# Three convolution steps and two output pieces move to other steps of a recurrence loop in a fused four-layer kernel

## The chip, the cores and the metric

The kernel runs on one core of one Trainium2 chip. The metric is the device time of one execution in microseconds. Before the change it was 4611.55 us, the median of 3 runs (4604.72 to 4618.95). The profile shown is of one execution of 4618.95 us.

A core has five engines that run their own instruction lists and meet through semaphores: TensorE (PE, matmuls; PEld is its weight loads), VectorE (DVE), ScalarE (ACT), GpSimd (POOL) and SyncE (SP, which here only starts loads).

## The reference, cut to what matters

The program computes eight blocks one after the other on a residual stream of 2 x 1024 x 256 floats. The change is in the seventh, a gated delta rule with a short causal convolution ahead of it:

```python
# q, k, v, z, b, a: projections of the normalised stream; 32 heads of 64
mixed = lax.conv_general_dilated(mixed, conv_w, (1,), [(K_CONV - 1, 0)], ...)   # 4 taps, per channel
g = -jnp.exp(A_log) * jax.nn.softplus(a + dt_bias)
beta = jax.nn.sigmoid(b)
q = _l2norm(q) * DK ** (-0.5)
k = _l2norm(k)

def step(Sstate, xs):
    q_t, k_t, v_t, g_t, b_t = xs
    Sstate = Sstate * jnp.exp(g_t)[..., None, None]
    kv = jnp.einsum('bhk,bhkv->bhv', k_t, Sstate)
    delta = (v_t - kv) * b_t[..., None]
    Sstate = Sstate + k_t[..., :, None] * delta[..., None, :]
    o_t = jnp.einsum('bhk,bhkv->bhv', q_t, Sstate)
    return (Sstate, o_t)

o = o * lax.rsqrt(var + EPS) * norm_weight * jax.nn.sigmoid(z)
return o.reshape(Bsz, Sl, VDIM) @ w_out.T          # added to the residual
```

## The kernel before, in words

`heads3` does this block. It cuts the work into 32 units, each one pair of heads of one batch row over all 1024 positions. Positions are taken in 16 chunks of 64, so that a unit has 16 matrix steps in the place of 1024 scalar ones. Inside a chunk the delta rule needs the inverse of a 64 x 64 triangular matrix. It is built in pieces: POOL inverts the 16 x 16 diagonal blocks by substitution (`solve`, L2385), and PE then combines blocks with 32 x 32 matmuls (`inverse_y`, `inverse_z`, `inverse_zt`, `inverse_below`, `inverse_above`).

Four units are in flight at once. In the round of unit u (n its number), t is the unit before it, which is normalised, gated and projected out; f the unit after it, whose inverse is being made; and p the one after that, whose q, k and v are projected and convolved.

Every engine has the order of its instructions written by hand, with a loop over the 16 chunks in the middle of a round:

- PE runs `states` (L2711). Step c does `across(c)`, the matmuls that need the state of chunk c (it waits for semaphore `s_d`), then `within(c + 1)`, and then `beside(c)`, a piece of work for another unit. `beside` is a list of such pieces, one or two to a step; the change edits what stands at c = 11 to 14.
- DVE runs `step` (L3147). Its loop variable is q. At q it waits for `s_p`, which PE's `across(q)` gives, makes the state of chunk q + 1 (L3168, the instructions that write `h_st`), and then does whatever the list holds for that q. An instruction that waits holds up all that stands behind it on its engine.
- `convolve(p, e)` (L3016) is one of nine passes over 1024 positions: kind e // 3 (0 key, 1 query, 2 value) and one earlier tap each. It is one instruction, L3024, that reads the raw projection `h_raw` and adds to `h_cv`, both in SBUF. Passes 0 to 5 of p are in this loop; 6 to 8 come in the next round.
- `scatter(f, k)` (L3087, instruction L3090) turns the blocks that POOL inverted into `h_xx`. It waits for `xm_d`, which POOL's `sided` gives (L2432, then L2433) behind the 30 small instructions of `solve` (L2399 and L2400 in turn). PE's `inverse_y`, at c = 9, starts with `hold(xd_d, 2 * f[0] + 1)`, a wait for the first of the two.
- `below(f)` (L3115, instruction L3118) copies a result of `inverse_below` out of PSUM. PE's `inverse_above`, at c = 14, starts with `hold(x_d, ...)` and `hold(y4_d, 2 * f[0] + 2)`; one of the two counts of `y4_d` in a round is this copy, the other is ACT's (L2919).
- `out_part(t, 3, j)` (L2567, L2573) is half of the last quarter of t's output projection; `add(t, k)` (L3099, L3103) adds quarter k to the residual on DVE and counts `xa`.

Of the kernel before, what the change touches and what calls it, by code (L numbers as in the profile page):

```python
# [2232 lines left out]
def heads3(core, ct, beta, gl, eg, egr, gcs):  # L2233
# [5 lines left out]
    with Phase(core, "h3") as ph:  # L2239
# [233 lines left out]
        def _(pe):  # L2473
# [134 lines left out]
            def inverse_zt(f, beside=None):  # L2608
                for part in range(2, 4):
                    if beside:  # L2610
                        beside(part - 2)
                    last = turned_z(range(GC4 * part, GC4 * (part + 1)))
                last.then_inc(xy, 1)
# [97 lines left out]
            def states(t, u, f, p):  # L2711
                n, pr, b = u

                def beside(c):
# [39 lines left out]
                    if c == 11 and f:  # L2754
                        hold(v_ev, f[0] + 1)
                        hold(ev, 6 * p[0] + 5) if p else hold(xa, 4 * n + 2)
                        inverse_z(f, (lambda k: project(p, 5, k) if k < 3 else None) if p else None)
                    if c == 12 and f:
                        inverse_zt(f, (lambda k: project(p, 5, 3) if k == 0 else None) if p else None)
                    if c == 13:  # L2760
                        if f:
                            inverse_below(f)
                        if t:
                            pe.wait_ge(xa, 4 * n + 3)
                            out_part(t, 3, 0)
                    if c == 14:
                        if f:
                            inverse_above(f)
                        if t:
                            out_part(t, 3, 1)  # L2770

                def within(c):

# [57 lines left out]
            for n in range(UNITS3):  # L2831
                t, u, f, p = (unit(n + k) for k in (-1, 0, 1, 2))
# [179 lines left out]
        def _(dve):  # L3012
# [134 lines left out]
            def step(t, u, f, p):  # L3147
                n, pr, b = u
# [14 lines left out]
                for q in range(NC3 - 1):  # L3163
                    dve.wait_ge(s_p, (NC3 - 1) * n + q + 1)
                    if q == 0:
                        last = dve.tensor_copy(st[:, 1, :], ps[:, D3, 0:HALF])
                    else:
                        last = dve.scalar_tensor_tensor(out=st[:, q + 1, :], in0=st[:, q, :], scalar=scal(gcs, pr, b)[:, q:q + 1],  # L3168
                                                        in1=ps[:, D3 + q % 2, 0:HALF], op0=ALU.mult, op1=ALU.add)
                    last.then_inc(s_d, 1)  # L3170
                    if f and q == 0:
                        decayed_queries(f)
                    if f and q in (1, 2):
                        convolve(f, q + 6)
                    if t and q in (4, 5):
                        gate(t, q - 4)
                    if t and q in (6, 8, 11):
                        add(t, (6, 8, 11).index(q))
                    if f and q == 8:
                        for k in range(2):  # L3180
                            scatter(f, k)
                    if f and q == 9:
                        values(f)
                    if f and q == 10:
                        masked(f)
                    if f and q in (12, 13):
                        refined(f, q - 12)
                    if f and q == 13:
                        below(f)
                    if p and q in (9, 10, 11, 12, 14):  # L3190
                        convolve(p, (9, 10, 11, 12, 14).index(q) + (q > 11))
                    if p and q == 11:
                        convolve(p, 3)
                if f:
                    above(f)
                if t:
# [330 lines left out]
```

## Time and profile before

| | |
|---|---|
| median of 3 runs | 4611.55 us (4604.72 to 4618.95) |
| the profiled execution | 4618.95 us, of which the profile's span is 4616.9 us |
| PE busy | 4005.8 us, 87% of the span |
| DVE, ACT, POOL busy | 2340.1, 1677.6, 1230.1 us |
| the rounds of `heads3` | the recurrence steps from about 2796 to 4410 us of the span |
| TensorE's clock as granted | 0.90 of full over the span |

How to read it: the page gives busy shares for the whole program, which is a sequence of eight blocks with different limits. For this change only the stretch of `heads3` matters. There "idle before, releaser" of an instruction says for how long its engine had nothing to run and which other engine ended that; "issue" is idle time in which the engine waited for nothing that the profile shows. PEclk is the share of full TensorE clock granted in a stretch; the engine runs at 2.4 GHz or at half of it.

### The profile page before, as it was taken

The page shows a single profiled execution, that of the slowest core. Times are in us where ns is not written, and L with a number is a line of the kernel's source. Part 1 is how long each engine was busy: PE and PEld are TensorE (multiplying, and loading weights), DVE is VectorE, ACT ScalarE, POOL GpSimd, SP SyncE. Part 2 cuts the span into 40 slices and gives each one's busy share as a digit, 9 for nine tenths or more (in the row PEclk, how much of TensorE's full clock was granted, in tenths as well). Part 3 has the DMA queues.
Part 4 walks back from the last instruction along what each step waited for, and adds up shares of the span by engine and source line. Part 5 has one row for each costly group of instructions (what it writes and reads, how often), then busy time and mean ns, then how long its engine had stood idle before and what let it go on. Part 6 is the DMA issues. An engine that isn't in the chain of part 4 may idle for free. (4 is left out here: it accounts for less than half of the span.)

```text
span 4616.9 us, 104428 instructions
## 1 busy us (share of the span) xinstructions
PE 4005.8 (87%) x45031; PEld 2427.9 (53%) x45090; DVE 2340.1 (51%) x4106; ACT 1677.6 (36%) x2632; POOL 1230.1 (27%) x1755
## 2 busy tenths in 40 slices
PE   7789768999995885877989959999999999999869
PEld 3323465555543653444745636656666666666636
DVE  5852334454555134244042246767776677767641
ACT  2047312121112111323111035565566556665532
POOL 2000020000003243121000014555455545555512
PEclk8779859999997995888989978999999999999989
DMA  1000000000003441000010000000000000000000
GB/s 48 1 1 1 29 0 26 11 0 11 11 4 109 128 122 39 0 1 23 0 55 1 0 15 9 9 8 9 9 9 11 11 9 10 9 9 9 6 15 19
DMA packets 37963, 91.85 MB, mean 20 GB/s; under 512 B 6992, under 2 KB 27251, under 8 KB 33998
## 3 DMA queue, kind: packets, MB, share of 16 engines
q1 hardware_dynamic: 27150, 69.45, 4.5%
q0 software_dynamic: 6144, 11.62, 0.8%
q8 instruction: 359, 5.88, 0.5%
q10 hardware_dynamic: 4224, 4.19, 0.3%
q14 instruction: 86, 0.70, 0.0%
HBM read 69.96 MB, written 20.45 MB: 20 GB/s over the span
## 5 line engine op out<-in xcount | busy, mean ns | idle before, releaser
L2503 PE MATMUL ps<-h_normT,h_w 128*128 128x512 f32 (+1 forms) x1008 | 423.7, 525 | 27.3 <-DVE h_xx L3090 20.3
L3024 DVE SCALAR_TENSOR_TENSOR h_cv<-h_raw,h_cw,h_cv 128x1023 f32<-128x1023 f32 (+2 forms) x288 | 391.6, 1369 | 19.5 <-ACT h_cv L2851 18.5
L3168 DVE SCALAR_TENSOR_TENSOR h_st<-h_st,d_gcs,ps 128x64 f32<-128x64 f32 x448 | 123.6, 276 | 341.2 <-PE ps L2799 341.1
L2850 ACT ACTIVATE h_raw<-ps 128x512 f32<-128x512 f32 x192 | 114.2, 595 | 401.1 <-PE ps L2503 400.3
L2503 PEld LDWEIGHTS ps<-h_normT,h_w 128*128 128x128 f32 x1008 | 164.7, 189 | 132.6 <-issue 115.1
L2400 POOL TENSOR_TENSOR h_gm<-h_gm,h_tmp 128x15 f32<-128x15 f32 (+7 forms) x480 | 218.8, 456 | 37.6
L837 PE MATMUL ps<-a_probT,a_v 128*128 128x512 f32 x512 | 227.6, 603 | 0.8 <-DVE a_probT L975 0.8
L1965 PE MATMUL ps<-h_normT,e_wgu 128*128 128x512 f32 (+1 forms) x448 | 204.3, 600 | 4.7 <-DMA e_wd<-in_e_wd 3.5
L1124 POOL MEMSET r_zero<- 128x2048 f32 x1 | 1.8, 1805 | 728.1 <-POOLq L54 728.1
L2799 PEld LDWEIGHTS ps<-h_st,h_mT 64*64 64x64 f32 x1792 | 90.5, 133 | 197.7 <-issue 193.3
L407 ACT ACTIVATE a_prob<-ps 128x1024 f32<-128x1024 f32 (+1 forms) x192 | 153.9, 810 | 59.9 <-PE ps L335 21.2
L2399 POOL TENSOR_TENSOR h_tmp<-h_gm 128x15 f32<-128x15 f32 (+7 forms) x480 | 159.0, 331 | 59.2 <-DVE h_gm L3077 24.1
L932 ACT ACTIVATE a_prob<-ps,a_nbias 128x1024 f32<-128x1024 f32 x64 | 71.3, 1114 | 284.5 <-DVE a_nbias L985 284.5
L2408 POOL TENSOR_TENSOR h_xT<-h_xx,d_const 32x512 f32<-32x512 f32 x64 | 66.3, 1035 | 396.9 <-DVE h_xx L3113 394.5
L2573 PE MATMUL ps<-h_wo,h_o 128*128 128x256 f32 x512 | 166.6, 441 | 5.3 <-DVE h_o L3096 3.6
L448 DVE TENSOR_REDUCE a_mx<-ps 128x2 f32<-128x1024 f32 (+2 forms) x192 | 169.0, 951 | 1.8 <-PE ps L296 0.9
L2803 PE MATMUL ps<-h_pT,h_st 64*64 64x64 f32 x1920 | 162.6, 246 | 2.3 <-issue 2.3
L837 PEld LDWEIGHTS ps<-a_probT,a_v 128*128 128x128 f32 x512 | 98.7, 194 | 124.8 <-issue 123.7
L148 PE MATMUL ps<-ident,h_norm 128*128 128x128 f32 x256 | 47.1, 370 | 134.8 <-DVE h_norm L127 134.8
L975 DVE COPY a_probT<-ps 128x512 f32<-128x512 f32 x128 | 82.6, 685 | 155.1 <-PE ps L887 155.1
L2799 PE MATMUL ps<-h_st,h_mT 64*64 64x64 f32 x1792 | 150.1, 243 | 8.6 <-DVE h_st L3168 4.4
L2785 PE MATMUL ps<-h_ka,h_u 64*64 64x64 f32 x2048 | 143.6, 222 | 0.2 <-issue 0.2
(538 smaller groups left out, 9377.8 us busy)
## 6 DMA issues: line engine op xcount, KB each, us to landing
m_wgu<-in_m_wgu SPq DMA_DIRECT2D x8, 1408.0 KB
h_w<-in_d_w SPq DMA_DIRECT2D x48, 128.0 KB, 2.4
m_wd<-in_m_wd SPq DMA_DIRECT2D x8, 704.0 KB
m_rows_in<-r_zero SPq DMA_DIRECT2D x4, 1024.0 KB, 13.8
e_xe<-m_rows_in SPq DMA_DIRECT2D x8, 512.0 KB
m_rows_out<-e_y ACTq DMA_DIRECT2D x8, 512.0 KB, 11.3
e_wgu<-in_e_wgu SPq DMA_DIRECT2D x1, 3520.0 KB
a_t_raw<-in_t_w SPq DMA_DIRECT2D x4, 768.0 KB
```

What stands on the lines that cost most here:

```text
L407: act.activation(prob[:, u % 3, :, c0:BANK], ps[:, 2 * (u % 3):2 * (u % 3) + 2, c0:BANK], ACT.Exp, scale=1.0 / float(np.sqrt(D0))).then_in ...
L448: dve.tensor_reduce(mx[:, b * NQ + qt, part, m:m + 5:4], ps[:, 2 * (n % 3):2 * (n % 3) + 2, 0:w], AX.X, ALU.max).then_inc(mx_ready, 1)
L837: last = pe.matmul(ps[:, 6 + m, :], v[:, b * NQ + kt, m * P:(m + 1) * P], probT[:, blk % 2, kt, :], start=(kt == 0), stop=(kt == NQ - 1))
L1965: last = pe.matmul(ps[0:m, 3 * (n % 2) + s, :], wgu[:, k, s, c * P:c * P + m], hT[:, k, tok], start=(k == 0), stop=(k == KC - 1))
L2399: c.link(pool.tensor_tensor(part, column, row, ALU.mult))
L2400: c.link(pool.tensor_tensor(target, target, part, ALU.subtract))
L2503: last = pe.matmul(ps[:, PROJ[m], lo:hi], w[:, kind, k, :], hT[:, k, b * S + tb * BANK + lo:b * S + tb * BANK + hi], start=(k == 0), stop= ...
L2573: last = pe.matmul(ps[:, POUT[k], j * H:(j + 1) * H], o[:, tile * P:(tile + 1) * P], wo[:], start=True, stop=True)
L2785: last = pe.matmul(res(h, c), u_[rows(own), c, :], ka[b][rows(own), c, 1, :], start=True, stop=(c == 0), tile_position=(64 * own, 64 * (1 ...
L2799: last = pe.matmul(ps[rows(h), D3 + c % 2, 0:HALF], mT[rows(h), c, :], st[rows(h), c, :], start=False, stop=True, tile_position=(64 * h, 6 ...
L2803: last = pe.matmul(res(h, c), st[rows(h), c, :], pT[rows(h), c, :], start=False, stop=True, tile_position=(64 * h, 64 * (1 - h)))
L3024: dve.scalar_tensor_tensor(out=d, in0=raw[:, kind, 0:S - back], scalar=tap(pr, kind, TAPS3 - 1 - back), in1=d, op0=ALU.mult, op1=ALU.add). ...
```

## The change

It has three parts, all in the order of work. No instruction is added or dropped.

1. On DVE the passes 0 to 5 of `convolve(p, ...)` stood at q = 9, 10, 11, 11, 12, 14. Now they stand at q = 3, 5, 6, 9, 10, 12.
2. On DVE `below(f)` moves from q = 13 to q = 14, where it stands behind that step's state update.
3. On PE the fourth piece of `project(p, 5)` moves from `inverse_zt` (c = 12) into `inverse_z` (c = 11); `out_part(t, 3, 0)` moves from c = 13 to c = 12, with the wait for `xa` ahead of it, and `out_part(t, 3, 1)` from behind `inverse_above` at c = 14 to behind `inverse_below` at c = 13.

```diff
@@ beside(c), PE
                     if c == 11 and f:
                         hold(v_ev, f[0] + 1)
                         hold(ev, 6 * p[0] + 5) if p else hold(xa, 4 * n + 2)
-                        inverse_z(f, (lambda k: project(p, 5, k) if k < 3 else None) if p else None)
-                    if c == 12 and f:
-                        inverse_zt(f, (lambda k: project(p, 5, 3) if k == 0 else None) if p else None)
+                        inverse_z(f, (lambda k: project(p, 5, k)) if p else None)
+                    if c == 12:
+                        if t:
+                            pe.wait_ge(xa, 4 * n + 3)
+                        if f:
+                            inverse_zt(f, (lambda k: out_part(t, 3, 0) if k == 0 else None) if t else None)
+                        elif t:
+                            out_part(t, 3, 0)
                     if c == 13:
                         if f:
                             inverse_below(f)
                         if t:
-                            pe.wait_ge(xa, 4 * n + 3)
-                            out_part(t, 3, 0)
-                    if c == 14:
-                        if f:
-                            inverse_above(f)
-                        if t:
                             out_part(t, 3, 1)
+                    if c == 14 and f:
+                        inverse_above(f)
@@ step, DVE
-                    if t and q in (6, 8, 11):
-                        add(t, (6, 8, 11).index(q))
+                    if t and q == 6:
+                        add(t, 0)
+                    if t and q == 8:
+                        add(t, 1)
...
+                    if t and q == 11:
+                        add(t, 2)
                     if f and q in (12, 13):
                         refined(f, q - 12)
-                    if f and q == 13:
+                    if f and q == 14:
                         below(f)
-                    if p and q in (9, 10, 11, 12, 14):
-                        convolve(p, (9, 10, 11, 12, 14).index(q) + (q > 11))
-                    if p and q == 11:
-                        convolve(p, 3)
+                    if p and q in (3, 5, 6, 9, 10, 12):
+                        convolve(p, (3, 5, 6, 9, 10, 12).index(q))
```

Lines behind the first edit stand one lower in the changed kernel: the state update L3168 is L3169 there, the convolution L3024 is L3025, PE's L2799 is L2800.

DVE before, from the state update of q = 4 to the transposes of q = 8 (`h_o` is the gating, `x_resid` an `add`, `h_xx` the `scatter` pair):

```order
L3096 SCALAR_TENSOR_TENSOR h_o<-h_o,h_nw,h_sq 128x512
L3168 SCALAR_TENSOR_TENSOR h_st<-h_st,d_gcs,ps 128x64
L3096 SCALAR_TENSOR_TENSOR h_o<-h_o,h_nw,h_sq 128x512
L3168 SCALAR_TENSOR_TENSOR h_st<-h_st,d_gcs,ps 128x64
L3103 TENSOR_TENSOR x_resid<-ps,x_resid 128x512
L3168 SCALAR_TENSOR_TENSOR h_st<-h_st,d_gcs,ps 128x64 x2
L3103 TENSOR_TENSOR x_resid<-ps,x_resid 128x512
L3090 STREAM_TRANSPOSE h_xx<-h_wc 128x16x2x16 x2
```

And now, from the convolution that is put in at q = 3:

```order
L3025 SCALAR_TENSOR_TENSOR h_cv<-h_raw,h_cw,h_cv 128x1023
L3169 SCALAR_TENSOR_TENSOR h_st<-h_st,d_gcs,ps 128x64
L3097 SCALAR_TENSOR_TENSOR h_o<-h_o,h_nw,h_sq 128x512
L3169 SCALAR_TENSOR_TENSOR h_st<-h_st,d_gcs,ps 128x64
L3097 SCALAR_TENSOR_TENSOR h_o<-h_o,h_nw,h_sq 128x512
L3025 SCALAR_TENSOR_TENSOR h_cv<-h_raw,h_cw,h_cv 128x1022
L3169 SCALAR_TENSOR_TENSOR h_st<-h_st,d_gcs,ps 128x64
L3104 TENSOR_TENSOR x_resid<-ps,x_resid 128x512
L3025 SCALAR_TENSOR_TENSOR h_cv<-h_raw,h_cw,h_cv 128x1021
L3169 SCALAR_TENSOR_TENSOR h_st<-h_st,d_gcs,ps 128x64 x2
L3104 TENSOR_TENSOR x_resid<-ps,x_resid 128x512
L3091 STREAM_TRANSPOSE h_xx<-h_wc 128x16x2x16 x2
```

Three instructions on `h_cv` now stand ahead of the transposes in this stretch, where none stood.

DVE before, from q = 12 to the end of the round (`h_y` is `below`, `h_xT` is `above`, the last row is `add(t, 3)`):

```order
L3168 SCALAR_TENSOR_TENSOR h_st<-h_st,d_gcs,ps 128x64
L3113 TENSOR_TENSOR h_xx<-h_xx,ps 128x512
L3024 SCALAR_TENSOR_TENSOR h_cv<-h_raw,h_cw,h_cv 128x1022
L3168 SCALAR_TENSOR_TENSOR h_st<-h_st,d_gcs,ps 128x64
L3113 TENSOR_TENSOR h_xx<-h_xx,ps 128x512
L3118 TENSOR_SCALAR h_y<-ps 32x512
L3168 SCALAR_TENSOR_TENSOR h_st<-h_st,d_gcs,ps 128x64
L3024 SCALAR_TENSOR_TENSOR h_cv<-h_raw,h_cw,h_cv 128x1021
L3123 TENSOR_SCALAR h_xT<-ps 32x16x32
L3103 TENSOR_TENSOR x_resid<-ps,x_resid 128x512
```

And now:

```order
L3169 SCALAR_TENSOR_TENSOR h_st<-h_st,d_gcs,ps 128x64
L3114 TENSOR_TENSOR h_xx<-h_xx,ps 128x512
L3025 SCALAR_TENSOR_TENSOR h_cv<-h_raw,h_cw,h_cv 128x1021
L3169 SCALAR_TENSOR_TENSOR h_st<-h_st,d_gcs,ps 128x64
L3114 TENSOR_TENSOR h_xx<-h_xx,ps 128x512
L3169 SCALAR_TENSOR_TENSOR h_st<-h_st,d_gcs,ps 128x64
L3119 TENSOR_SCALAR h_y<-ps 32x512
L3124 TENSOR_SCALAR h_xT<-ps 32x16x32
L3104 TENSOR_TENSOR x_resid<-ps,x_resid 128x512
```

The copy into `h_y` has changed places with the state update of q = 14.

PE before, from `inverse_below` at c = 13 to the turning of f's keys in the next round (two 32 x 32 groups, each with an output half `h_wo,h_o` behind it):

```order
L2491 MATMUL ps<-h_xx,h_nT 32x32 x32
L2573 MATMUL ps<-h_wo,h_o 128x256
L2799 MATMUL ps<-h_st,h_mT 64x64 x2
L2803 MATMUL ps<-h_pT,h_st 64x64 x2
L2785 MATMUL ps<-h_ka,h_u 64x64 x2
L2491 MATMUL ps<-h_xx,h_y 32x32 x32
L2573 MATMUL ps<-h_wo,h_o 128x256
L2803 MATMUL ps<-h_pT,h_st 64x64 x2
L2521 MATMUL ps<-d_const,h_cv 64x64 x32
```

And now:

```order
L2491 MATMUL ps<-h_xx,h_nT 32x32 x32
L2573 MATMUL ps<-h_wo,h_o 128x256
L2800 MATMUL ps<-h_st,h_mT 64x64 x2
L2804 MATMUL ps<-h_pT,h_st 64x64 x2
L2786 MATMUL ps<-h_ka,h_u 64x64 x2
L2491 MATMUL ps<-h_xx,h_y 32x32 x32
L2804 MATMUL ps<-h_pT,h_st 64x64 x2
L2521 MATMUL ps<-d_const,h_cv 64x64 x32
```

Behind the second group no output half follows; the two halves stand one step earlier each, and the first of them took the place that a piece of `project(p, 5)` had at c = 12.

## Rows read from the trace of the kernel before

**Rows 1.** The page: the span, section 1, and the granted clock of section 2.

```profile
span 4616.9 us, 104428 instructions
PE 4005.8 (87%) x45031; PEld 2427.9 (53%) x45090; DVE 2340.1 (51%) x4106; ACT 1677.6 (36%) x2632; POOL 1230.1 (27%) x1755
PEclk8779859999997995888989978999999999999989
```

**Rows 2.** Stretches: length, busy (count) of PE PEld DVE ACT POOL, PEclk, DMA, GB/s.

```profile
2850.00:4330.00 1480.00, 1413.20 (x31123) 913.38 (x31149) 1041.86 (x1606) 881.98 (x1403) 795.42 (x1268) 0.97 0.03 9
4191.30:4241.40 50.10, 47.99 (x1083) 30.91 (x1083) 36.05 (x58) 30.79 (x50) 27.74 (x44) 1.00 0.05 16
3414.50:3467.00 52.50, 50.52 (x1083) 32.61 (x1083) 36.12 (x58) 30.95 (x50) 27.73 (x44) 0.93 0.01 3
```

**Rows 3.** Waits of PE, 2850 to 4400 us: us in total, times, longest.

```profile
PE ps L2491 <- issue: 27.0, 37, 1.7
PE ps L2503 <- DVE h_xx L3090: 18.9, 27, 0.7
```

**Rows 4.** Timeline of POOL in `solve`: start, us, instruction, [idle before].

```profile
3418.49 0.27 POOL L2399 TENSOR_TENSOR h_tmp<-h_gm 128x48 f32<-128x48 f32 x1
3418.84 1.25 POOL L2400 TENSOR_TENSOR h_gm<-h_gm,h_tmp 128x48 f32<-128x48 f32 x1
...
3428.86 1.29 POOL L2432 TENSOR_TENSOR h_wc<-h_gm,d_const 128x512 f32<-128x512 f32 x1
```

**Rows 5.** Timeline of POOL, the first unit's `solve`, in the start-up.

```profile
2754.48 0.25 POOL L2399 TENSOR_TENSOR h_tmp<-h_gm 128x39 f32<-128x39 f32 x1
2754.81 1.28 POOL L2400 TENSOR_TENSOR h_gm<-h_gm,h_tmp 128x39 f32<-128x39 f32 x1
...
2761.58 1.32 POOL L2399 TENSOR_TENSOR h_tmp<-h_gm 128x60 f32<-128x60 f32 x1
...
2769.85 1.28 POOL L2432 TENSOR_TENSOR h_wc<-h_gm,d_const 128x512 f32<-128x512 f32 x1
```

**Rows 6.** Timeline of DVE in the same stretch of the start-up.

```profile
2754.68 8.05 DVE L3024 SCALAR_TENSOR_TENSOR h_cv<-h_raw,h_cw,h_cv 128x1023 f32<-128x1023 f32 x6 [1.60 <-ACT h_cv L2851]
2771.17 2.08 DVE L3090 STREAM_TRANSPOSE h_xx<-h_wc 128x512 f32<-128x512 f32 x2 [8.43 <-POOL h_wc L2432]
```

**Rows 7.** Timeline of DVE in one round, q = 2 to 14.

```profile
3418.67 1.28 DVE L3024 SCALAR_TENSOR_TENSOR h_cv<-h_raw,h_cw,h_cv 128x1021 f32<-128x1021 f32 x1
...
3423.08 0.28 DVE L3168 SCALAR_TENSOR_TENSOR h_st<-h_st,d_gcs,ps 128x64 f32<-128x64 f32 x1 [2.03 <-PE ps L2799]
...
3426.84 0.28 DVE L3168 SCALAR_TENSOR_TENSOR h_st<-h_st,d_gcs,ps 128x64 f32<-128x64 f32 x1 [0.51 <-PE ps L2799]
...
3429.15 0.28 DVE L3168 SCALAR_TENSOR_TENSOR h_st<-h_st,d_gcs,ps 128x64 f32<-128x64 f32 x1 [1.43 <-PE ps L2799]
...
3431.40 1.93 DVE L3090 STREAM_TRANSPOSE h_xx<-h_wc 128x512 f32<-128x512 f32 x2
...
3446.68 0.70 DVE L3118 TENSOR_SCALAR h_y<-ps 32x512 f32<-32x512 f32 x1 [1.20 <-PE ps L2491]
3447.59 0.28 DVE L3168 SCALAR_TENSOR_TENSOR h_st<-h_st,d_gcs,ps 128x64 f32<-128x64 f32 x1 [0.20 <-PE ps L2799]
3447.78 1.28 DVE L3024 SCALAR_TENSOR_TENSOR h_cv<-h_raw,h_cw,h_cv 128x1021 f32<-128x1021 f32 x1
```

**Rows 8.** Timeline of PE in the same round, c = 7 to 14.

```profile
3428.76 0.27 PE L2799 MATMUL ps<-h_st,h_mT 64*64 64x64 f32 x2
...
3432.58 0.67 PE L2503 MATMUL ps<-h_normT,h_w 128*128 128x256 f32 x2 [0.72 <-DVE h_xx L3090]
...
3445.64 1.00 PE L2491 MATMUL ps<-h_xx,h_nT 32*32 32x32 f32 x50 [0.84 <-issue]
...
3447.20 0.27 PE L2799 MATMUL ps<-h_st,h_mT 64*64 64x64 f32 x2
...
3447.58 1.84 PE L2491 MATMUL ps<-h_xx,h_y 32*32 32x32 f32 x64
```

## The prediction

> **What bounds the kernel now.** I read the page first [rows 1]: PE is busy for 87% of the span, but its share over eight blocks says little about one of them. The stretches come next [rows 2]. In the 1480 us of the changed block PE is busy for 1413.20, that is 95%; DVE for 70% and POOL for 54%. So PE sets the pace of a round, and what it waits for is added to the time one for one. A round at full clock takes 50.10 us; one in which the granted clock is 0.93 on average takes 52.50 us with the same 1083 matmuls. The table of waits says how little PE waits [rows 3]: 27.0 us in 37 places that end in "issue", and 18.9 us in 27 places, at most 0.7 each, for the first transpose of `scatter` at c = 9. DVE's tail of a round, which this change unloads, does not stand in it: no row names a convolution, and the state update L3168 holds PE up for next to nothing. What is to be gained from moving DVE work away from q = 11 to 14 is therefore near zero. What can be lost depends on who else uses the steps into which it moves.
>
> **Part 1, three convolutions to q = 3, 5 and 6.** On DVE itself they fit. A convolution takes 1.28 us [rows 7]; DVE is idle for 2.03 us before the state update of q = 4, 0.51 before that of q = 6 and 1.43 before that of q = 7 [rows 7]. The update of q = 4 is not touched. That of q = 6 would come some 0.6 us later, at about 3427.5, and that of q = 7 some 0.3 later; PE needs the first at 3428.76 [rows 8] and the second a whole step later, so neither makes PE wait. Cost on this way: nothing, covered by the matmuls of `beside(6)` and `beside(7)`.
>
> The cost lies with POOL. In the same steps POOL runs `solve`, small instructions in one chain. In these rows the instruction on 128x48 that stands beside nothing takes 0.27 us, and its neighbour of the same size, begun 0.17 us after the convolution of 3418.67, takes 1.25 [rows 4, 7]: 0.98 us more, for one convolution. The start-up shows it six times in a row. Six convolutions take DVE 8.05 us from 2754.68 [rows 6], and from 2754.81 on six instructions of POOL's chain that cost 0.25 before take about 1.3 each, the last of them at 2761.58 [rows 5]. So one convolution lengthens the chain by about 1.0 us, and three by 3.0.
>
> What waits for the chain: L2432 ends at 3428.86 + 1.29 = 3430.15 [rows 4], the transposes begin at 3431.40 [rows 7]. The slack is 1.25 us. Where there was none, in the start-up, the transposes began 0.04 us behind L2432 (2769.85 + 1.28 = 2771.13, and 2771.17) [rows 5, 6]. So the first transpose comes 3.0 - 1.25 + 0.04 = 1.8 us later, and PE, which already waits 0.72 us for it [rows 8], then waits 2.5. Nothing of PE's work stands between that wait and the pieces behind it, so all 1.8 us count. Rounds that have a p: 30. Sum: 30 x 1.8 = 54 us. Bounds: 0 if POOL's chain is not stretched by a convolution at these places; at most the whole convolution, 3 x 1.28 = 3.84, less 1.25, with 0.04: 2.63 us a round, 79 us. I take 1.8, as seven convolutions in the rows agree on 1.0.
>
> The Trainium skill, "SBUF — State Buffer", section "Who interferes with whom", says that a Vector instruction with two inputs in SBUF contends with a GpSimd instruction that reads SBUF, and that the loser is held for the whole instruction of the other. By that rule a convolution would cost the chain up to its own 1.28 us and this part 79 us; the rows have 0.98, since POOL loses only what is left of the convolution when its instruction comes up, and a little of POOL's own work is inside.
>
> The other three passes land at q = 9, 10 and 12, where passes of the same length stood before; POOL waits for `x_d` there. Nothing for them. The two that leave q = 11 and the one that leaves q = 14 free DVE where PE did not wait for it: no gain.
>
> **Part 2, `below` behind the state update of q = 14.** In the round of rows 7 and 8 PE begins c = 14 at 3447.20; the update of q = 14 begins 0.39 us later, at 3447.59, and the next DVE instruction at 3447.78. Before, `below` had run at 3446.68, as soon as `inverse_below` was done, and was over at 3447.38, 0.2 us before `inverse_above` began at 3447.58. Now it can begin no earlier than 3447.78, takes 0.70, and PE resumes at about 3448.48 + 0.15 = 3448.63. (The 0.15 is an estimate: half of the transposes' 1.93 us puts the end of the first near 3432.4, and PE starts at 3432.58 [rows 7, 8].) That is 1.05 us later than 3447.58. Behind the waiting instruction on PE stand `inverse_above`, the last step of the recurrence and the turning of keys, and nothing can pass. Rounds that have an f: 31. Sum: 33 us. Bounds: 0 if something else already holds PE there for as long, and 1.3 us a round (40 us) if the wake-up takes twice as long. I take 33.
>
> **Part 3, the pieces on PE.** The same matmuls are issued. The wait for `xa` moves to c = 12, more than 4 us after `add(t, 2)` is made at q = 11; it costs nothing, covered by the 4 us of `beside(11)`. Before, `out_part(t, 3, 1)` filled the gap between `inverse_above` and the next round, where DVE must still do `above` and `add(t, 3)` before PE may overwrite a bank. With it gone I allow 0.2 us a round, +6. Against it: among the 27.0 us of "issue" idle [rows 3] some fall behind c = 13, and a PE that stands at c = 14 anyway has less of them later, -6. They cancel.
>
> **The clock.** The rounds lose clock only in their tail, around the tiny matmuls of c = 13 and 14 (the group of 50 at 3445.64 takes 1.00 us with 0.84 idle ahead, and the 64 at 3447.58 take 1.84) [rows 2, 8]. The mean over the block is 0.97, so about half of the rounds are like the third stretch of rows 2 and half like the second. Part 2 puts an idle microsecond into this tail and leaves it without its last output half; part 1 puts 2.5 us of idle between the turning of values and the projection pieces at c = 9. I expect that nearly every round falls to half clock in its tail, and some at c = 9. If the mean goes from 0.97 to 0.93, that is 4/7 of the 2.40 us between the two rounds: 1.4 us, and with 30 rounds 41 us; I take 40. Bounds: 0 (PE idles while the clock is low, or it does not fall), and 30 x 2.4 = 72 us when the half clock comes to a second place in each round.
>
> **The sum.** 54 + 33 + 0 + 40 = 127 us. The profiled execution took 4618.95 us (span 4616.9), so 4746 in its terms; it was the slowest of three runs, 0.16% above the median. In terms of the median: 4611.55 + 127 = 4738 us, 2.8% slower.
>
> **Rivals.**
> - Only part 2 bites (11%). POOL's chain has room that I misread, or the convolutions fall between its instructions. For it: 1.25 us of slack; one convolution alone would be hidden. Against it: seven stretched instructions in rows 4 and 5. Time: 33, and some 15 of clock, 4660 us.
> - The clock falls twice in each round, at c = 9 and in the tail (7%). For it: 2.5 us of idle at c = 9. Against it: at c = 9 a wait of 0.72 us leaves the full clock, and big matmuls follow at once. Time: 54 + 33 + 72, and up to 25 more where POOL's loss is a whole convolution, 4770 to 4795 us.
> - Faster (4%). The 0.84 us of "issue" idle at c = 13 [rows 8] comes from many tiny matmuls in a row; the projection piece put among those of c = 11 spreads them. If it went in each of 30 rounds, that is -25 us, 4587 us. It decides only if both new waits stay under 0.4 us a round. Against it: the stretch from `inverse_zt` to `inverse_below` has the same instructions as before, with an output half in the place of the projection piece.
> - Nothing changes (2%): `below` is held by ACT's share of `y4_d` in any case, and POOL is early. 4612 us.
>
> **How the numbers follow.** My forecast (76%): 4738 us, its own range 4690 to 4785. With it the case that only part 2 bites is let in at its upper part: range 4662 to 4788. A difference below 0.3%, 14 us, can't be told from none. Faster by more: 0.04. Within: 0.02. Slower by more: 0.94, from the forecast, the first two rivals and what they leave between them.
>
> **What would show it.** In the profile of the changed kernel: PE's wait for `h_xx` L3091 at c = 9 grows from 0.7 to about 2.5 us in 30 rounds (some 75 us in all), and it is POOL's L2432 that ends DVE's idle time before the transposes; three more of POOL's `solve` instructions take about 1.3 us. PE waits for `h_y` L3119 (or for DVE at c = 14) about 1 us in 31 rounds. The granted clock of the block falls from 0.97 to about 0.93. Rounds take about 54 us instead of 51.5. The forecast is wrong if the transposes still start behind `add(t, 1)` without idle time, or if PE goes from c = 14 into `inverse_above` without a wait.

## The result and the profile after

The changed kernel takes 4742.39 us (median of 4 runs, 4736.49 to 4759.59), the one before 4611.12 on the same chip: ratio 1.029, 95% interval 1.0257 to 1.0322. Run again on another chip it has 1.0253 (1.0228 to 1.0277), 4726.58 us. The forecast was 4738.

The page of the changed kernel, the lines that answer to [rows 1] (busy time, instructions; the granted clock in 40 slices):

```profile
span 4768.5 us, 104428 instructions
PE 4072.2 (85%) x45031; PEld 2470.0 (52%) x45090; DVE 2336.5 (49%) x4106; ACT 1674.7 (35%) x2632; POOL 1302.4 (27%) x1755
PEclk9689759999986985888899878999999998999879
```

The same instructions, and yet PE is busy 66 us longer. Stretches of the changed kernel (length, busy time and count of PE, PEld, DVE, ACT, POOL, PEclk, DMA share, GB/s): the whole block, a round, a round with two drops of the clock, and the fourth block, which nobody touched:

```profile
2695.10:4583.60 1888.50, 1684.56 (x34738) 1092.05 (x34770) 1181.41 (x1857) 1005.92 (x1600) 963.58 (x1411) 0.90 0.03 9
3119.80:3174.30 54.50, 50.55 (x1083) 32.79 (x1083) 36.13 (x58) 30.73 (x50) 30.24 (x44) 0.94 0.05 15
3773.40:3832.20 58.80, 53.34 (x1083) 34.25 (x1083) 36.49 (x58) 30.71 (x50) 29.27 (x44) 0.88 0.04 13
1387.00:1806.00 419.00, 278.30 (x1220) 190.82 (x1220) 133.19 (x333) 56.79 (x122) 142.91 (x150) 0.80 0.33 105
```

And of the kernel before, the two blocks in the same columns:

```profile
2652.90:4431.70 1778.80, 1625.07 (x34738) 1052.18 (x34770) 1185.01 (x1856) 1008.60 (x1600) 890.29 (x1411) 0.94 0.03 9
1389.20:1763.90 374.70, 265.81 (x1220) 185.71 (x1220) 133.22 (x332) 56.79 (x121) 143.65 (x150) 0.85 0.37 118
```

The block grew by 109.7 us. PE is busy 59.5 us longer with the same number of matmuls, which is what lower clock does, and idle for 203.9 in the place of 153.7 us, 50.2 more. DVE's busy time did not change; POOL's grew by 73 us with the same 1411 instructions. The other 44 us of this one profile lie in the fourth block (419.0 against 374.7), and came back in no other execution that was profiled, as told below. That execution took 4770.52 us and is not among the 4 runs of the median.

PE's waits in the changed kernel, 2850 to 4530 us (us in total, times, longest), which answer to [rows 3]:

```profile
PE ps L2503 <- DVE h_xx L3091: 62.5, 30, 4.2
PE ps L2491 <- DVE h_y L3119: 31.7, 30, 1.3
PE ps L2538 <- issue: 9.0, 27, 0.5
PE ps L2491 <- issue: 8.2, 12, 1.3
```

Both waits that were forecast stand at the top, 30 times each; the "issue" idle time ahead of the tiny matmuls fell from 27.0 to 8.2 us.

One round, DVE and POOL in order of time, against [rows 4, 7]:

```profile
3126.23 1.32 DVE L3025 SCALAR_TENSOR_TENSOR h_cv<-h_raw,h_cw,h_cv 128x1023 f32<-128x1023 f32 x1
3126.55 1.16 POOL L2400 TENSOR_TENSOR h_gm<-h_gm,h_tmp 128x60 f32<-128x60 f32 x1
...
3131.57 1.30 DVE L3025 SCALAR_TENSOR_TENSOR h_cv<-h_raw,h_cw,h_cv 128x1022 f32<-128x1022 f32 x1
3131.88 1.15 POOL L2400 TENSOR_TENSOR h_gm<-h_gm,h_tmp 128x55 f32<-128x55 f32 x1
3132.99 0.68 DVE L3104 TENSOR_TENSOR x_resid<-ps,x_resid 128x512 f32<-128x512 f32 x1
3133.11 0.27 POOL L2399 TENSOR_TENSOR h_tmp<-h_gm 128x48 f32<-128x48 f32 x1
3133.46 0.29 POOL L2400 TENSOR_TENSOR h_gm<-h_gm,h_tmp 128x48 f32<-128x48 f32 x1
3133.59 1.27 DVE L3025 SCALAR_TENSOR_TENSOR h_cv<-h_raw,h_cw,h_cv 128x1021 f32<-128x1021 f32 x1
3133.82 1.15 POOL L2399 TENSOR_TENSOR h_tmp<-h_gm 128x39 f32<-128x39 f32 x1
...
3136.67 1.28 POOL L2432 TENSOR_TENSOR h_wc<-h_gm,d_const 128x512 f32<-128x512 f32 x1
...
3137.99 2.06 DVE L3091 STREAM_TRANSPOSE h_xx<-h_wc 128x512 f32<-128x512 f32 x2 [1.25 <-POOL h_wc L2432]
...
3154.59 0.28 DVE L3169 SCALAR_TENSOR_TENSOR h_st<-h_st,d_gcs,ps 128x64 f32<-128x64 f32 x1 [1.76 <-PE ps L2800]
3154.91 0.70 DVE L3119 TENSOR_SCALAR h_y<-ps 32x512 f32<-32x512 f32 x1
```

A POOL instruction that comes up 0.3 us into a convolution ends 0.16 us behind it (3126.23 + 1.32 = 3127.55, and 3126.55 + 1.16 = 3127.71): it is held until the convolution is over. The third, which comes up 0.23 us into its convolution, ends 0.11 us behind it. Beside `add`, which has one input in SBUF and one in PSUM, POOL's instructions take 0.27 and 0.29 us. The transposes start 0.04 us behind L2432, and `below` behind the state update of q = 14. The same round on PE, against [rows 8]:

```profile
3139.19 0.67 PE L2503 MATMUL ps<-h_normT,h_w 128*128 128x256 f32 x2 [2.04 <-DVE h_xx L3091]
...
3142.83 0.45 PE L2491 MATMUL ps<-h_xx,h_nT 32*32 32x32 f32 x32
...
3154.21 0.27 PE L2800 MATMUL ps<-h_st,h_mT 64*64 64x64 f32 x2
...
3155.75 1.84 PE L2491 MATMUL ps<-h_xx,h_y 32*32 32x32 f32 x64 [1.09 <-DVE h_y L3119]
```

At c = 9 four projection pieces alternate with four groups of 32 tiny matmuls, here from 3139.19 to 3143.28, 4.09 us. In a round in which the clock fell to half right behind the wait, the same work takes from 3792.78 to 3798.66, 5.88 us:

```profile
3792.78 0.67 PE L2503 MATMUL ps<-h_normT,h_w 128*128 128x256 f32 x2 [2.08 <-DVE h_xx L3091]
...
3798.01 0.65 PE L2491 MATMUL ps<-h_xx,h_nT 32*32 32x32 f32 x32
```

### The profile page after: what moved, and what is told of

Same layout as the page of the kernel before. It is cut to its first block and busy times, and to the rows that moved or that the text cites. A ratio compares the mean times of both kernels' runs of the same rounds, so it can differ in the third digit from the quotient of the medians.

```text
span 4768.5 us, 104428 instructions
## 1 busy us (share of the span) xinstructions
PE 4072.2 (85%) x45031; PEld 2470.0 (52%) x45090; DVE 2336.5 (49%) x4106; ACT 1674.7 (35%) x2632; POOL 1302.4 (27%) x1755
## 3 DMA queue, kind: packets, MB, share of 16 engines
q8 instruction: 359, 5.88, 0.5%
## 5 line engine op out<-in xcount | busy, mean ns | idle before, releaser
L2503 PE MATMUL ps<-h_normT,h_w 128*128 128x512 f32 (+1 forms) x1008 | 441.0, 544 | 69.2 <-DVE h_xx L3091 62.5
L3025 DVE SCALAR_TENSOR_TENSOR h_cv<-h_raw,h_cw,h_cv 128x1023 f32<-128x1023 f32 (+2 forms) x288 | 384.2, 1335 | 20.0 <-ACT h_cv L2852 18.9
L3169 DVE SCALAR_TENSOR_TENSOR h_st<-h_st,d_gcs,ps 128x64 f32<-128x64 f32 x448 | 122.5, 274 | 386.6 <-PE ps L2800 386.6
L2400 POOL TENSOR_TENSOR h_gm<-h_gm,h_tmp 128x15 f32<-128x15 f32 (+7 forms) x480 | 265.2, 552 | 37.6
L2399 POOL TENSOR_TENSOR h_tmp<-h_gm 128x15 f32<-128x15 f32 (+7 forms) x480 | 188.9, 394 | 65.0 <-DVE h_gm L3078 29.9
L2800 PEld LDWEIGHTS ps<-h_st,h_mT 64*64 64x64 f32 x1792 | 91.2, 134 | 196.7 <-issue 192.3
L2800 PE MATMUL ps<-h_st,h_mT 64*64 64x64 f32 x1792 | 151.1, 245 | 6.1 <-DVE h_st L3169 3.9
L2491 PE MATMUL ps<-h_xx,h_y 32*32 32x32 f32 x6144 | 126.4, 205 | 33.3 <-DVE h_y L3119 32.6
```

The costliest lines, as they stand in the source:

```text
L2399: c.link(pool.tensor_tensor(part, column, row, ALU.mult))
L2400: c.link(pool.tensor_tensor(target, target, part, ALU.subtract))
L2491: last = pe.matmul(ps[quarter(to), n, c * DB2:(c + 1) * DB2], lhsT(r, c), rhs(r, c), start=True, stop=True, tile_position=(32 * r, 32 * to))
L2503: last = pe.matmul(ps[:, PROJ[m], lo:hi], w[:, kind, k, :], hT[:, k, b * S + tb * BANK + lo:b * S + tb * BANK + hi], start=(k == 0), stop= ...
L2800: last = pe.matmul(ps[rows(h), D3 + c % 2, 0:HALF], mT[rows(h), c, :], st[rows(h), c, :], start=False, stop=True, tile_position=(64 * h, 6 ...
L3025: dve.scalar_tensor_tensor(out=d, in0=raw[:, kind, 0:S - back], scalar=tap(pr, kind, TAPS3 - 1 - back), in1=d, op0=ALU.mult, op1=ALU.add). ...
```

## The experiments

The theory: the loss is two new waits of PE, at c = 9 (POOL's chain held up by convolutions) and c = 14 (`below`), plus the clock that falls around them. Rivals are told with each run. In the table the block's length, PE's busy time in it and its waits come from one profile of each kernel; "c = 9" is the wait for `h_xx` (L3090 before), "c = 14" that for `h_y`, "issue" the idle time ahead of the tiny matmuls. "Half at c = 9" and "in the tail" count the rounds, of 31, in which half clock began there, by the trace's record of the granted clock; the "tail" is c = 13, c = 14 and the start of the next round. Where only one or two rounds are counted at c = 9, nearly all of them are the first or the last one. The ratio is of the timed runs, against the kernel before on the same chip. A block is one execution's, and executions of one kernel differ by 10 us and more (4600.33 to 4610.45 in ten of the kernel before), so a few us between two blocks mean nothing.

| kernel | ratio (95%) | block us | PE busy | c = 9 | c = 14 | issue | half at c = 9 / in the tail |
|---|---|---|---|---|---|---|---|
| before | | 1778.8 | 1625.1 | 18.9 | 0 | 27.0 | 1 / 16 |
| before, again | 0.9998 (0.9988-1.0008) | 1775.9 | 1631.1 | 19.9 | 0 | 26.2 | 2 / 16 |
| changed | 1.0290 (1.0257-1.0322) | 1888.5 | 1684.6 | 62.5 | 31.7 | 8.2 | 13 / 26 |
| changed, again | 1.0253 (1.0228-1.0277) | 1885.1 | 1680.9 | 58.1 | 30.4 | 7.7 | 13 / 28 |
| part 1 alone | 1.0151 (1.0096-1.0206) | 1844.0 | 1662.6 | 57.2 | 0 | 24.0 | 16 / 15 |
| part 2 alone | 1.0118 (1.0102-1.0135) | 1816.7 | 1652.6 | 18.7 | 29.9 | 16.2 | 2 / 22 |
| part 3 alone | 0.9985 (0.9974-0.9995) | 1762.2 | 1616.5 | 19.3 | 0 | 15.9 | 1 / 7 |
| one convolution | 1.0006 (0.9994-1.0017) | 1786.1 | 1637.7 | 17.6 | 0 | 22.6 | 2 / 16 |
| two convolutions | 1.0031 (1.0016-1.0045) | 1789.4 | 1631.1 | 33.1 | 0 | 20.3 | 3 / 10 |
| one SBUF input | 1.0075 (1.0049-1.0100) | 1816.7 | 1654.0 | 18.4 | 31.9 | 13.3 | 2 / 26 |
| pieces ahead, changed | 1.0155 (1.0131-1.0178) | 1837.3 | 1641.9 | 6.1 | 31.5 | 19.1 | 5 / 23 |
| part 2, filled | 1.0019 (1.0004-1.0035) | 1782.3 | 1624.4 | 18.9 | 9.9 | 19.5 | 2 / 11 |
| part 3, pieces ahead | 0.9951 (0.9938-0.9965) | 1748.5 | 1606.9 | 1.6 | 0 | 22.2 | 2 / 9 |
| that, convolutions moved | 0.9955 (0.9939-0.9971) | 1748.5 | 1612.1 | 3.2 | 0 | 24.0 | 1 / 10 |

**The parts apart.** Part 1 alone:

```diff
-                    if p and q in (9, 10, 11, 12, 14):
-                        convolve(p, (9, 10, 11, 12, 14).index(q) + (q > 11))
-                    if p and q == 11:
-                        convolve(p, 3)
+                    if p and q in (3, 5, 6, 9, 10, 12):
+                        convolve(p, (3, 5, 6, 9, 10, 12).index(q))
```

Expected: 

> The kernel before with part 1 alone: the convolutions of p at q = 3, 5, 6, 9, 10, 12; below and all of PE's list as before. Theory (POOL's chain stretched by the three convolutions): PE's wait for the first transpose is 2.05 us a round, as in the changed kernel (62.5 us in all against 18.9), POOL's L2432 ends DVE's idle time ahead of the transposes, no wait of PE for h_y, and half clock at c = 9 in about a quarter of the rounds: +44 us of waiting and 20 to 30 of clock, so about +70 us, ratio 1.013 to 1.018. Rival (DVE's own list is too full at q = 5 and 6): PE would wait for h_st at c = 7 or 8 and the transposes would start late behind add(t, 1), with POOL done before; the same time, another releaser. Rival (the two waits only hurt together): under +25 us.

Part 2 alone is `q == 13` to `q == 14` for `below(f)`. Expected: 

> The kernel before with part 2 alone: below at q = 14 behind the state update. Theory: PE waits 1.05 us at c = 14 for h_y in 30 or 31 rounds (32 us), part of the 27 us of issue idle time goes (10 to 19 us), and the tail's clock falls more often (10 to 20 us): +25 to +40 us, ratio 1.005 to 1.009; PE's wait at c = 9 stays at 0.7. Rival (ACT's share of the same semaphore holds PE anyway): 0.

Part 3 alone is the first hunk of the change's diff. Expected: 

> The kernel before with part 3 alone: the projection piece at c = 11 and the two output halves at c = 12 and 13, both DVE parts as before. Theory (forecast): between -10 and +15 us; the same PE work, issue idle time within 5 us of before, a short wait for x_resid ahead of the next round's decay. Rival (moving an output half out of the tail lets the clock fall in nearly every round by itself): +20 to +35 us, block's granted clock 0.95 or less. Rival (the spread helps the supply of instructions): issue idle down by 15 us, -15 us or more.

Part 1 alone brings PE's wait at c = 9 to 57.2 us with no wait at c = 14, part 2 alone the other way about. PE waits for `h_st` no longer than before (4.3 us in the block against 4.4), so DVE's own list was not too full. Part 2 costs more than expected (1.0118 against at most 1.009), and part 3 is a small gain, inside its range: half clock in the tail falls from 16 rounds to 7, and the "issue" idle time, expected within 5 us of before, from 27.0 us to 15.9. Part 1 is inside its range too, with half clock at c = 9 in 16 rounds where a quarter of them was expected. Blocks summed against the mean of the two profiles of before, 1777.4: +66.6, +39.3 and -15.2 make +90.7; together they cost +109.4. But the profile of part 2 is of the fastest of its four executions (4647.66 us, their median is 4660.09), and the three ratios add up to +2.54%, where the changed kernel has +2.90% and +2.53%. So the parts add up within the noise, and whether they cost something more together is not shown.

**Is it the changed block alone?** The kernel before again, and the changed kernel again, both without an edit. Expected: 

> The kernel before, unchanged, once more, for its profile. In the profile of the changed kernel the fourth block (experts, untouched) took 419.0 us against 374.7 before. Theory (that block's length differs from execution to execution): this profile, or those of the other runs here, shows it at other values than 374.7, by 10 us and more. Rival (the change shifts something for that block, as the place of the instructions in memory): it is 374 to 376 here and in every program laid out as before. Ratio 0.998 to 1.002 either way.

> The changed kernel, unchanged, once more. Open: in its first profile the fourth block (experts, untouched) took 419.0 us where five profiles of other kernels have 373.8 to 374.7, and the sum of the three parts alone is +2.55% against +2.9%. Theory (that 44 us was one execution's): the block takes 374 to 376 here, and the ratio is 1.025 to 1.030. Rival (it belongs to this program): about 419 again, and then some of the +2.9% lies outside the changed block.

The fourth block took 374.7 and 376.4 us, and every other profile has it within 4 us of 374.7. The expectation that it differs by 10 us and more from execution to execution did not come true in these, but the 44 us of the first profile belong to that one execution and not to the change. What made it longer there no run shows.

**How many convolutions does POOL's slack hold?** One in the chain of POOL, and, behind the dots, two:

```diff
+                    if p and q == 3:
+                        convolve(p, 0)
+                    if p and q in (10, 11, 12, 14):
+                        convolve(p, (10, 11, 12, 14).index(q) + 1 + (q > 11))
...
+                    for e, at_q in enumerate((3, 5, 11, 11, 12, 14)):
+                        if p and q == at_q:
+                            convolve(p, e)
```

Expected: 

> The kernel before with one convolution of p moved, to q = 3; the others at q = 10, 11, 11, 12, 14. Theory (slack of 1.25 us ahead of the transposes, each convolution lengthens POOL's chain by 0.86): solve takes 14.9 us where it took 14.0, the transposes still start behind add(t, 1), PE's wait at c = 9 stays at 0.7, ratio 0.998 to 1.002. Rival (every convolution in the chain costs PE its share at once): PE's wait grows by 0.4 or more a round, +13 us or more, with clock +20.

> The kernel before with two convolutions of p moved, to q = 3 and 5; the others at q = 11, 11, 12, 14. With none and one moved PE's wait at c = 9 is 0.7 us, with three 2.05. Theory (slack of 1.25 us, 0.86 us for each): solve takes 15.6 us, L2432 ends 0.45 us behind the point at which the transposes started; PE waits 1.15 to 1.25 us, 33 us in all against 18.9; ratio 1.002 to 1.006. Rival (the clock needs no more than this to fall at c = 9): the same wait, ratio 1.008 or more.

Against 0, 1, 2 and 3 convolutions `solve` of the thirteenth unit takes 14.0, 14.8, 15.7 and 16.5 us, and the wait at c = 9 is 18.9, 17.6, 33.1 and 57 to 62 us. The first is free, the second costs what is over the slack. The measured wait of two, 33.1 us, is the one worked out.

**Is it the second input in SBUF?** The changed kernel with the key passes as reductions:

```diff
+                if kind == 0 and n >= 2:
+                    dve.tensor_reduce(spare[:], raw[:, kind, 0:S - back], AX.X, ALU.add).then_inc(cv_d, 1)
+                    return
                 d = cv[:, kind, back:S]
```

Expected: 

> The changed kernel, with the three key passes of the convolution (kind 0, units from the third on) replaced by a reduction over the same 1024 positions of h_raw into one column: an instruction of about the same length at the same three places, with one input in SBUF in the place of two. This leaves the key convolution out, so the numbers are not the reference's. Theory (what stretches POOL's chain is the second SBUF input of the pass, not that DVE works or that the list is longer): solve goes from 16.5 back to 14.0 us, PE's wait at c = 9 from 58 us back to 19, and with the clock 50 to 70 us come back: ratio 1.010 to 1.014. Rival (any long DVE instruction that reads SBUF beside solve does it, or DVE's list itself): solve stays at 15.5 us or more, the wait at 40 us or more, ratio 1.02 or more.

DVE and POOL of that kernel in order of time; L3026 is the reduction, L2400 and L2401 are POOL's chain, L2433 the instruction behind it:

```profile
3123.69 0.75 DVE L3101 SCALAR_TENSOR_TENSOR h_o<-h_o,h_nw,h_sq 128x512 f32<-128x512 f32 x1
3123.92 0.65 POOL L2400 TENSOR_TENSOR h_tmp<-h_gm 128x48 f32<-128x48 f32 x1
3124.35 1.21 DVE L3026 TENSOR_REDUCE h_spare<-h_raw 128x1 f32<-128x1022 f32 x1
3124.64 0.28 POOL L2401 TENSOR_TENSOR h_gm<-h_gm,h_tmp 128x48 f32<-128x48 f32 x1
3125.01 0.26 POOL L2400 TENSOR_TENSOR h_tmp<-h_gm 128x39 f32<-128x39 f32 x1
```

Beside a DVE instruction of 1.21 us with one SBUF input POOL's instructions take 0.28 and 0.26 us, as when alone; beside the gating, which has two, one takes 0.65. The wait at c = 9 is back at 18.4 us. POOL is busy for 885.1 us in this block, against 962.0 in the changed kernel, and the small instructions of `solve` for 376.2, against 377.8 in the kernel before. The reduction is 0.07 us shorter than the pass and writes one column in the place of 1023. That it is the full-size write and not the second input is what this run alone leaves open; `add`, which writes 512 columns to SBUF and held nothing up (0.27 and 0.29 us beside it, above), speaks against it. The time came down further than expected, to 1.0075.

**Idle time or clock, at c = 9?** The changed kernel with

```diff
-                hold(xd_d, 2 * f[0] + 1)
                 for part in range(4):
                     if beside:
                         beside(part)
+                hold(xd_d, 2 * f[0] + 1)
+                for part in range(4):
```

Expected: 

> The changed kernel with one edit on PE: in inverse_y the four pieces of project(p, 4) stand ahead of the wait for the first transpose, in the place of one ahead of each quarter of the 32x32 matmuls. The transposes come as late as before (POOL's chain stays at 16.5 us), but PE has 2.5 us of matmuls to do meanwhile. Theory (what the late transposes cost is PE's idle time at c = 9, and half clock that follows it there): the wait of 62.5 us falls to under 5, half clock at c = 9 goes, and 60 to 95 us come back of the changed kernel's time: 4650 to 4685 us, ratio 1.009 to 1.016. Rival (the tiny matmuls left in one row run short of instructions or drop the clock): issue idle time at c = 9 to 11 of 20 us or more, half of the gain gone, 4700 us.

4672.94 us and 1.0155, inside the ranges, though the 54 us that came back on this chip (4726.58 - 4672.94) are under the 60 that were expected. The wait of 58 us falls to 6, but others come: 11.1 us for `h_st`, 9.1 for `h_norm`, and 11.4 more of "issue". So PE's idle time in the block is only 9 us less (195.4 against 204.2), while its busy time is 39 us less. That is clock only in part, because the edit also changes how the matmuls follow each other. In one round of this kernel c = 9 reads

```profile
3126.97 1.99 PE L2503 MATMUL ps<-h_normT,h_w 128*128 128x256 f32 x8
3129.14 1.28 PE L2491 MATMUL ps<-h_xx,h_nT 32*32 32x32 f32 x128 [0.18 <-DVE h_xx L3094]
```

which is 3.27 us for what took 4.09 in turn, at full clock in both. With 30 rounds that is about 25 us (an estimate from these two rounds); it leaves about 14 of the 39 us for the clock, which fell to half at c = 9 in 5 rounds in the place of 13. Both theories had a part of it: the gain in time is the one's, the idle time that returns at another place the other's. A clean split of idle time and clock this run does not give. Part 1 alone gives a better one: there the wait grew by 37.8 us against the mean of the two profiles of before, and PE's busy time by 34.5.

**And at c = 14?** Part 2 alone, and with `out_part(t, 3, 1)` ahead of `inverse_above`:

```diff
                     if c == 14:
-                        if f:
-                            inverse_above(f)
                         if t:
                             out_part(t, 3, 1)
+                        if f:
+                            inverse_above(f)
```

Expected: 

> The kernel before with part 2 (below at q = 14) and, at c = 14 on PE, out_part(t, 3, 1) ahead of inverse_above in the place of behind it. Theory (part 2 costs what PE stands idle at c = 14, and the clock that goes with it): the output half of some 0.57 us fills over half of the 1.05 us wait; PE's wait for h_y falls from 30 us to 12 to 18, the ratio from 1.0118 to 1.003 to 1.008. Rival (the loss of part 2 comes from the clock, which falls once the tail has any idle time): the wait falls as said but the granted clock of the block stays at 0.95 and the ratio at 1.009 or more.

PE's wait for `h_y` falls by 20 us, to 9.9 where 12 to 18 were expected, the block by 34.4, PE's busy time by 28.2. (Part 2's profile is of a fast execution and this one of the slowest of ten, so the ratios show more, about 46 us.) One output half in the right place undoes nearly the whole loss of part 2 (1.0118 to 1.0019), a little more than the theory had.

**A faster kernel.** Part 3, which by itself helps, and the idea of the pieces ahead of the wait, with two of the four:

```diff
+                for part in range(2):
+                    if beside:
+                        beside(part)
                 hold(xd_d, 2 * f[0] + 1)
                 for part in range(4):
-                    if beside:
+                    if beside and part >= 2:
                         beside(part)
```

Expected: 

> The kernel before with part 3 of the change (pieces on PE) and two of the four pieces of project(p, 4) ahead of the wait for the first transpose in inverse_y; both DVE parts as before. Theory: part 3 alone has ratio 0.9985; the wait of 0.7 us at c = 9 in some 28 rounds (19 us) is filled with matmuls that have to be done anyway: 0.994 to 0.996, 4578 to 4590 us. Rival (what is filled there comes back as a wait for masked or for the next projection): 0.998 to 1.000.

4585.91 us, 0.9951, inside the range. The wait at c = 9 fell to 1.6 us; the longest rows of the table of waits now are these (2850 to 4400 us):

```profile
PE ps L2491 <- issue: 22.2, 40, 1.3
PE ps L2521 <- issue: 12.1, 12, 1.4
PE ps L2538 <- DVE x_resid L3107: 11.1, 11, 1.6
```

The third row led to the last try, the convolutions at q = 3, 9, 10, 11, 11, 12. Expected: 

> The kernel before with part 3 of the change, two pieces of project(p, 4) ahead of the wait at c = 9, below at q = 13, and the convolutions at q = 3, 9, 10, 11, 11, 12: one in the chain of POOL, where there is slack for one, and none at q = 14, where in the same kernel without this PE waited 11 us in all for add(t, 3). Theory: that wait goes: ratio 0.992 to 0.9945. Rival (the longer chain eats the slack that the two pieces need, or DVE was not late because of the convolution): 0.995 or more.

That wait fell to 4.0 us and the time did not follow: 0.9955, the block 1748.5 us as without it. The idle time ahead of L2491 and L2521 grew by 4.6 us in its place. The rival had it.

## Why the prediction was right, step by step

- **PE sets the pace, DVE's tail is not in its way: right.** Nothing was gained from the emptier tail. Part 1 alone shows no fall of any wait that a convolution had caused.
- **Part 1, mechanism right, size too large.** Forecast 1.8 us a round and 54 us; the wait at c = 9 went from 0.7 to 2.04 us a round, 62.5 - 18.9 = 43.6 us. The mis-sized term is "one convolution lengthens the chain by about 1.0 us". The instructions of `solve` took 454.1 us in the changed block and 377.8 before: 76.3 us for 90 convolutions, 0.85 each; and 3 x 0.85 - 1.25 + 0.04 = 1.34 us, where the rows have 2.04 - 0.72 = 1.32. What POOL loses is what is left of the convolution when its next instruction comes up. In the round of [rows 4, 7] it came up 0.17 us into the convolution, and 0.13 in the start-up [rows 5, 6]; at the three new places 0.32, 0.31 and 0.23 us have gone by. The prediction had this mechanism, and took the size from rows in which POOL came up earlier.
- **The rule on the shared ports.** The Trainium skill, "SBUF — State Buffer", section "Who interferes with whom", draws the line at two SBUF inputs of the Vector instruction, and the run with one input agrees (`solve` not stretched, wait back at 18.4 us). By the same section of the Trainium skill the instruction that starts first keeps the shared ports to its end, and the other is blocked until then. The prediction read this as a price of up to the whole convolution, which would have made the wait 79 us longer. The rule's own price is the rest of the convolution, and with it the trace agrees: 1.32 - 0.32 us are left, and with 0.16 behind them that is the 1.16 us of the row.
- **Part 2: right.** 1.05 us a round were forecast and 1.09 stand in the row; 31.7 us in all against 33. The wake-up estimate of 0.15 us held: `below` ends at 3155.61 and PE starts at 3155.75.
- **Part 3: the idle terms nearly right, the clock the wrong way.** Forecast +6 and -6. The rows of the kernel before and of part 3 alone that bear on it:

```profile
PE ps L2538 <- issue: 6.8, 28, 0.4
PE ps L2521 <- issue: 5.8, 8, 1.3
PE ps L2491 <- issue: 15.9, 28, 1.7
PE ps L2521 <- issue: 12.9, 11, 1.8
PE ps L2538 <- DVE x_resid L3104: 9.4, 14, 1.3
```

The first two are before, the others part 3 alone. The wait ahead of the next round grew by 2.0 us (6.8 and 0.6 before, 9.4 now). Ahead of L2491 11.1 us went (27.0 to 15.9) and 7.1 came back ahead of L2521. PE's idle time in the block is 145.7 us, against 153.7 and 144.8 in the two profiles of before. What the forecast did not have is that the part alone raises the clock: half clock in the tail in 7 rounds in the place of 16, and 11.6 us less of busy time. It had counted the missing output half as a loss of clock; the two halves stand one step earlier, and the new order is the better one for the clock. Which of the three moved pieces does it no run separates.
- **The clock: right in kind, too small.** In the stretch of [rows 2], 2850 to 4330 us, it fell from 0.97 to 0.93, as forecast, and in the whole block from 0.94 to 0.90. 40 us were taken for it; PE's busy time grew by 59.5 us at the same 34738 matmuls. Half clock came at c = 9 as well, in 13 rounds of 31, for which the forecast had said "some" and priced none; at 5.88 - 4.09 us a round that is about 23 us (an estimate from the two rounds shown).
- **The sum.** Idle: forecast 87; the two waits grew by 43.6 + 31.7 = 75.3, and 50.2 are left of it, mostly because "issue" idle time ahead of L2491 fell by 18.8. Clock: 40 and 59.5. So 127 was forecast and 109.7 measured for the block; 4738 lies near both medians, and part of that nearness is luck, as the two errors point in opposite ways. The runs' medians lie 131 and 121 us above those of before, 10 to 20 us more than the blocks show. Outside the block the profiles of all kernels have 2827 to 2842 us, but for the first of the changed one (2880), so where the rest lies stays open.
- **The rivals.** "Only part 2 bites" is out by the run of part 1. "The clock falls twice in each round" came true in some rounds: half clock began at c = 9 in 13 and in the tail in 26, so its price of 72 us was too high, and the 40 too low. "Faster" has a true core that was priced wrongly: idle time ahead of the tiny matmuls did shrink with part 3, and part 3 alone is faster by 0.15%, but both new waits came with it. "Nothing changes" is out by both waits; it is the copy on DVE that PE waits for at c = 14 (1.09 us, `<-DVE h_y`).

## What to carry to other kernels

Before moving work of one engine into its idle time, look at what the other engines do in that time: a DVE pass with two SBUF inputs takes from a chain on POOL the time from POOL's next instruction to the end of the pass, and the idle time of DVE says nothing of POOL's slack (1.25 us here, enough for one pass and not for two). Where PE must wait anyway, put matmuls that have to be done in any case ahead of the wait; that gives back clock as well as idle time, and in this kernel a wait cost about as much in clock as in idle time (34.5 and 37.8 us for part 1 alone). Look also at what the new order does by itself: eight projection matmuls in one row and 128 tiny ones in another took 3.27 us, in turn 4.09. When an instruction is moved behind one that itself waits for PE, add up the way there and back: 0.38 + 0.32 + 0.70 + 0.14 us here, from PE's matmul to PE's next one.

## What the runs showed of the hardware that was not expected

- The clock counts as much as the waits. Idle time of 2.0 us at c = 9 gave half clock there in 13 to 16 rounds of 31; 0.7 us gave it in 1 or 2, and 1.2 us (two convolutions) in 3. In the tail a wait of 1.05 us raised the rounds with half clock from 16 to 22, and one output half of 0.6 us in it brought them down to 11.
- POOL's instruction is held until the DVE instruction with two SBUF inputs ends, and finishes 0.11 to 0.16 us behind it in the rows shown; three DVE passes a round added 76 us to the 378 us that `solve`'s instructions take in the block. DVE's passes were no longer for it: 1.27 to 1.32 us.
- PE's "issue" idle time ahead of the tiny matmuls is not fixed: 27.0 us in the kernel before, 15.9 with part 3 alone, 16.2 with part 2 alone, where PE's list is as before and only a wait has come, and 8.2 in the changed one, with the same matmuls. In the traces transfers of the instruction queue begin 2.2 to 2.7 us ahead of the end of most such gaps, which fits a supply of instructions that runs late; that was not tested.
